# Gated cross-attention with routed experts: all projections of a step in one place

**Profiler page.** One profiled execution on the slowest core, in us unless ns is written; L12 is line 12 of the kernel. 1 busy time (PEld: TensorE's weight loads), 2 busy tenths in 40 slices (PEclk: granted clock), 3 DMA queues, 4 the chain that ended last, 5 costly groups with the idle time before them and its releaser, 6 DMA issues.

```text
span 624.4 us, 17824 instructions
## 1 busy us (share of the span) xinstructions
PE 571.5 (92%) x5099; PEld 499.9 (80%) x5100; DVE 450.8 (72%) x1398; ACT 434.0 (70%) x1630; POOL 285.8 (46%) x565
## 2 busy tenths in 40 slices
PE   3879999999999999999999999999768989999881
PEld 2778989888898898989889898888757878778760
DVE  4577877878778788877878878786754656755556
ACT  2468878787878878887887887878834565555540
POOL 4264326263342625335253533524336545557642
PEclk9979999999999999999999999999977999999997
DMA  8050000000000000000000010000021322253486
GB/s 225 22 164 18 2 18 20 18 19 27 25 14 21 17 17 17 25 25 17 17 17 21 20 53 9 17 0 19 20 69 56 83 69 79 85 139 92 130 241 186
DMA packets 48472, 33.26 MB, mean 53 GB/s; under 512 B 5416, under 2 KB 45488, under 8 KB 48432
## 3 DMA queue, kind: packets, MB, share of 16 engines
q1 hardware_dynamic: 39152, 21.10, 12.8%
q0 software_dynamic: 4608, 9.51, 4.6%
q10 hardware_dynamic: 4672, 2.17, 1.3%
HBM read 19.03 MB, written 13.73 MB: 52 GB/s over the span
## 4 chain that ended last, share of the span: by engine, by line
PE 85%; DVE 4%; DMA 4%; issue 3%; ACT 1%; POOL 1%; SPq 1%; POOLq 0%; DVEq 0%; ACTq 0%
PE m L991 10%; PE sa L966 10%; PE pj L883 10%; PE pj L922 10%; PE m L978 9%; PE pj L884 7%; PE pj L885 7%; PE pj L1087 4%; PE m L1062 2%; PE sb L883 1%; PE sa L883 1%; PE sb L885 1%; PE sb L884 1%; DMA p_buf<-in_L_xattn_Wq 1%; PE pj L926 1%
## 5 line engine op out<-in xcount | busy, mean ns | idle before, releaser
L680 POOL DMA_INDIRECT results<-p_buf,places x80 | 77.8, 972 | 53.9 <-issue 27.5
L730 ACT ACTIVATE p_buf<-sa,neg_maxa 128x128 f32<-128x128 f32 x256 | 94.0, 392 | 4.4 <-DVE neg_maxa L1285 4.4
L539 POOL TENSOR_SCALAR ve<-mv 128x1 f32<-128x1 f32 (+1 forms) x48 | 19.0, 397 | 161.6 <-DVE mv L1239 140.0
L740 ACT COPY pT_buf<-m 128x512 f32<-128x512 f32 x128 | 69.2, 600 | 32.5 <-PE m L978 32.5
L730 ACT ACTIVATE p_buf<-sb,neg_maxb 128x128 f32<-128x128 f32 x256 | 91.7, 375 | 0.0
L624 POOL DMA_INDIRECT sorted_rows<-rows,slot x64 | 66.4, 1037 | 31.5 <-issue 17.8
L966 PE MATMUL sa<-qkT 64*128 64x128 f32 x512 | 74.3, 286 | 0.0
L966 PE MATMUL sb<-qkT 64*128 64x128 f32 x512 | 74.3, 286 | 0.0
L991 PE MATMUL m<-pT_buf,v 128*64 128x128 f32 x1024 | 70.3, 280 | 1.6 <-ACT pT_buf L740 1.6
L966 PEld LDWEIGHTS sa<-qkT 64*128 64x128 f32 x512 | 61.9, 188 | 9.3 <-issue 3.2
L978 PE MATMUL m<-ident,p_buf 128*128 128x128 f32 x512 | 67.9, 275 | 0.4 <-ACT oT L744 0.4
(11 more groups left out here) (194 smaller groups left out, 1588.3 us busy)
## 6 DMA issues: line engine op xcount, KB each, us to landing
xt<-sorted_rows SPq DMA_DIRECT2D x80, 65.0 KB, 1.9
qkT<-results SPq DMA_DIRECT2D x16, 256.0 KB, 4.3
x_in<-in_x SPq DMA_DIRECT2D x16, 128.0 KB, 2.2
c_in<-in_ctx SPq DMA_DIRECT2D x16, 128.0 KB, 2.3
out<-qkT ACTq DMA_DIRECT2D x8, 256.0 KB, 3.1
results<-p_buf,places POOLq DMA_INDIRECT x80, 2.3
sorted_rows<-pad_rows SPq DMA_DIRECT2D x2, 520.0 KB, 5.1
sorted_rows<-pad_rows SPq DMA_DIRECT2D x16, 65.0 KB
```

Of the source, the lines that this page charges most:

```text
L680: nc.gpsimd.indirect_dma_start(results, bass.IndirectOffsetOnAxis(places[:, r:r + 1], axis=0), y[:, r, :], None)\
L730: op = nc.scalar.activation(p_buf[:, c, m % PRING, i * P:(i + 1) * P], s_ps[m % 2][c][:, i * P:(i + 1) * P], ACT.Exp, bias=neg_max[c][:, m ...
L740: nc.scalar.copy(pT_buf[:, c, :], mixed(j, c)[:, :]).then_inc(probsT_ready[c], 1)
```

**Timings so far.**

- time, median of 3 runs: 628.92 us
- time of the profiled execution: 626.28 us
- its span: 624.4 us
- TensorE matmul busy: 571.5 us (92%)
- TensorE weight load busy: 499.9 us (80%)
- VectorE busy: 450.8 us (72%)
- ScalarE busy: 434.0 us (70%)
- GpSimd busy: 285.8 us (46%)
- chain that ended last, TensorE's share: 85%

**Computes.**

```
x = x + tanh(g_xattn) * attention(layernorm(x), ctx, ctx)   # 16 heads of 64
x = x + tanh(g_ffn)  * experts(layernorm(x))                # 8 experts, the best 2 per token

attention: qh = (q @ Wq.T) / 8;  kh = k @ Wk.T;  vh = v @ Wv.T      # 128 -> 16 * 64
           softmax(qh kh^T) vh, heads side by side, @ Wo.T + bo
experts:   logits = x @ router_w.T; top 2, gates by sigmoid, made to add up to 1
           sum over the 2 of gate * ((silu(x @ w_gate[e]) * (x @ w_up[e])) @ w_down[e])
```

**Modification.** The QK, V and XT fills of slots A and B go to slot C of the same step, in the same order but for XT, which stood before V part 1 and now stands behind it. X2T and RK stay in slot B, and the first body's two V fills of unit 0 as well. Each of TensorE, ScalarE and VectorE goes through the slots in this order. `then` is one larger in three of the four steps, and stays 6 in the third.

```diff
     ahead = {
-        0: {"A": [("QK", 2), ("QK", 3)], "C": [("QK", 4), ("QK", 5)]},
-        1: {"A": [("QK", 6)], "C": [("QK", 7)]},
-        2: {"A": [("V", 0), ("XT", 0)], "B": [("V", 1)], "C": [("V", 2), ("V", 3)]},
-        3: {"A": [("QK", 0)], "C": [("QK", 1)]},
+        0: {"C": [("QK", 2), ("QK", 3), ("QK", 4), ("QK", 5)]},
+        1: {"C": [("QK", 6), ("QK", 7)]},
+        2: {"C": [("V", 0), ("V", 1), ("XT", 0), ("V", 2), ("V", 3)]},
+        3: {"C": [("QK", 0), ("QK", 1)]},
     }[q]
...
-                    then = (5, 4, 6, 4)[j % US]
+                    then = (6, 5, 6, 5)[j % US]
```

**Effect.** New time over old: 1.0415, so slower.

| | before | after |
|---|---|---|
| time, median | 628.98 us | 654.51 us |
| ratio, with 95% interval | | 1.0415 (1.0371 to 1.0458) |
| time of the profiled execution | 626.28 us | 653.22 us |

The account below looks back on a forecast made before the run. The prediction took TensorE to bound the stretch. Per four steps, about +1.6 us of cost less 0.6 us saved gave +1.0 us, times sixteen +16 us: 644 us, range 628 to 660, slower by over 2% at 0.56.

Parts of the forecast that it names:

- What bounds the stretch: Where the change acts: TensorE bounds, busy all 80.00 us at full clock; VectorE and ScalarE at about 80%.
- What the change gives back: Fills chained behind the weighing: five separate groups fewer per four steps, 0.1 us each, about 0.6 us, 9 us over sixteen units.
- The second and fourth step: Steps with two QK fills behind the weighing: the prediction named no bank wait of the output projection and summed no cost.
- The third step: Five fills in a row: stall of 0.7 to 0.9 us for XT's bank, about 0.5 us for the first bank.
- The first step's four fills: Four QK fills in a row behind the weighing: about 0.4 us lost waiting for the two banks.
- The weighing close behind the turns: Weighing follows turns after only the scores; waiting for copies of turned weights costs 0.1 to 0.2 us, two of four steps.
- The exponentials: On ScalarE: five precede the move freeing the first bank, about 0.5 us; late ones push back copies, 0.1 to 0.2 us.

**Why the forecast was right in direction and range, and wrong in its parts.**

The change puts all projections of a step behind the weighing. The kernel went from 628.98 to 654.51 us, ratio 1.0415. I had forecast 644 us with a range of 628 to 660, slower as the likeliest. A step turns its softmax weights, makes scores and weighs values; between these stand the fills, which are projections, the turned inputs of later projections, and the output projection. **The main cause is one: in the rows of fills behind the weighing TensorE waits for the two PSUM banks that the fills use by turns, because a bank is asked for again before its last fill has been moved out.** With fills spread over the step, the matmuls between them gave the moves time. Per unit of four steps the time rose by 1.79 us, from 26.98 to 28.77. Of this 0.98 us stand in the third step, whose row has five fills: with this step alone changed, the kernel took 643.42 us beside 629.75, that is 13.7 of the 25.5 us. Another 0.50 us stand in the second and fourth step, where the output projection now comes 0.35 us behind the last matmul ahead of it and came 0.12 us behind before, because its bank still holds a projection. The last 0.31 us stand in the first step. With one projection of each step put back between turns and scores, the kernel took 643.19 us, 11.3 us less than the changed one, and the second and fourth step were as short as before the change.

- **What bounds the stretch: right.** TensorE was busy for all of an 80 us window at the full granted clock, 2.4 GHz. After the change it got through 737 matmuls in such a window where it had been 789, at the same clock.

- **What the change gives back: this step failed.** I counted five fewer groups per four steps at 0.1 us each and more for values, 0.6 us or 9 us in all, from one comparison: a V fill of 0.89 us alone between scores and weighing, of 0.69 us in a row. Only that one place saves it, 0.2 us a unit. The other groups stood between turns and scores, and there a Q fill cost 0.69 to 0.71 us, no more than its six matmuls at 0.117 us each: there was nothing to save. Nor did these projections hide anything: the scores start 0.21 us behind the start of a projection's last matmul, and 0.20 us behind the last turn where no projection stands between.

- **The second and fourth step: a cost that I put at nothing.** Two fills behind the projection that moved stands the output projection, which takes the same bank. The forecast looked for waits only where four or five fills stood in a row. This cost 0.50 us a unit.

- **The third step: right in size, partly for another reason.** I forecast 0.7 to 0.9 us for the bank of the turned inputs, freed only after a cast on ScalarE and a subtraction on VectorE, and 0.5 us for the first bank, delayed by ScalarE's copies and exponentials: 1.2 to 1.4 us together. The waits and restarts of the row come to 1.34 us, but to 0.44 us for the bank of the turned inputs and 0.37 us for the first, whose move was never late: it began 0.04 us after its fill had ended, in each of 13 units. The other 0.53 us are a wait that I had not seen. Less 0.15 us of waits that the step had before, and the 0.2 us saved, this makes the 0.98 us. The move of the second V fill (V1) now stood on VectorE behind the selection of the experts and began 0.40 us late in ten of 13 units. With the turned inputs at the end of the row the third step fell from 7.78 to 7.12 us. With one projection and the turned inputs between turns and scores the kernel took 643.44 us, no less than with the turned inputs in the row (643.19); in both the last fills waited for V1's bank. Only when V1 was also moved ahead of the selection did it take 635.76 us.

- **The first step's four fills: right.** I forecast 0.4 us for the banks, less 0.1 for one group fewer, and the step became 0.31 us longer.

- **The weighing close behind the turns: 0.1 to 0.2 us for two steps of four forecast, nothing measured.** It takes 1.02 to 1.03 us before and after. The copies of the turned weights were ready in time.

- **The exponentials: no cause.** With the old cut at the new places the kernel took 656.04 us.

The sum was +1.0 us a unit (+1.6 less 0.6), and 1.79 us were measured. The terms as I listed them come to 1.7 us of cost at the least and not 1.6, 16 us on 629 make 645 and not 644, and 9 us off 629 make 620 and not 622; these slips are small. The larger errors were a saving of 0.6 us where 0.2 was to be had, and a cost of 0.5 us that was left out. Both made the forecast too low, and the time lay in the range because the range was wide. That the third step's sum came out right is luck in part, as an overrated wait stood in for an unseen one. To go from units to the whole I took sixteen; 25.5 us over 1.79 us is fourteen, since the first unit's projections stand ahead of the steps and the last units have none or few to make for later ones.

What stays open: with one projection and the turned inputs back between turns and scores, and V1 moved first, 0.51 us a unit, or 6 us in all (635.76 beside 629.71), remained. They stand chiefly in the first step, where the last of three projections in a row starts 0.06 us after the move that frees its bank, though that move was in time. No run took this wait away alone, nor was a third bank tried.

**What to carry to other kernels.**

When transfers share two buffers in turn, write down for each fill which earlier fill's move frees its buffer, and what stands ahead of that move in the moving engine's program; count every user of the buffers, not only those that you moved. Here a move takes 0.59 to 0.69 us and the hand-overs on both sides add 0.1 to 0.3 us, and a chained projection takes 0.69 to 0.70 us, so even moves in time hold up a row of three. Work spread over a step hides such moves, a row does not. Where one wait is taken away and the time stays, look for another wait on the same path before you call the first harmless. And when you read what a group of matmuls costs from first start to first start, check the sum with its neighbours: a group can look longer or shorter only because the next one's first start is recorded earlier or later.

**What the runs showed of the hardware.**

TensorE spends a little more time where the shape of the weights changes. The profile's rows give that shape: 128*128 for turns and projections, 64*128 for the scores, 128*64 for the weighing. From the last matmul of one group to the first of the next it took 0.20 us from turns to scores, 0.21 from Q to scores, 0.20 from scores to weighing and 0.20 from weighing to a projection; with the shape kept and no wait it took 0.11 to 0.12 us (K to turns, K to WO), and 0.17 us from X2T to RK. From turns to a projection, both 128*128, the second matmul came 0.23 us behind the last turn, two usual distances. That the shape is the reason is argued from these pairs; no run changed it.

The weight loads go with this. The load of the scores starts 0.20 us behind the start of the last matmul ahead of it, 0.07 us before that one ends, behind turns (204.74 beside 204.81 us) as behind a projection (249.24 beside 249.31), with no other engine to wait for. The Trainium skill, "TensorE: Matmul & The Clock Gate", in Part 3 under what overlaps and what doesn't, says that weight loads overlap with running matmuls only when their row groups differ. By that rule the load of the scores, whose rows are among those the turns use, has to wait, and the trace agrees to within those 0.07 us. The load of a projection uses the same rows as the turns and was still early (248.34 us, while the last turn ran until 248.61); Part 2 of that page, on the steps of a matmul, allows for this where the load goes to the background weight buffer. No run here shows which buffer was used.

A wait costs more than its own length: the first matmul after it is followed by the second 0.34 us later in a V fill and 0.22 us later in a Q or K fill, where 0.23 and 0.12 us are usual in a row. The first fill behind the weighing shows the same 0.34 and 0.22 us without a wait.
